# One slot of a two-stack transformer kernel: the output product in two halves, v's second projection in another bank, and new orders on three engines

## The chip, the cores and the metric

The kernel runs on one Trainium2 chip, on 8 cores, each core with one sequence of the batch and no traffic between them. The metric is the device time in microseconds of the slowest core.

## What is computed

`x` is 8 sequences of 256 tokens with 128 features. The reference adds half of a feed-forward and attention stack, then a memory layer with a recurrence over the tokens, then the same stack again with the same weights:

```python
x = x + 0.5 * stack(layernorm(x))
x = x + memory_layer(layernorm(x))
x = x + 0.5 * stack(layernorm(x))
```

A stack has 6 layers. With the first half of the features taken from the token itself and the second half from the token before it (`shift_tokens`), each layer does:

```python
qkv = shift_tokens(x) @ Wqkv                    # 128 -> 3 * 1024
q = l2norm(q) * qs;  k = l2norm(k) * ksc        # 16 heads of 64
q, k = rotary(q, scale), rotary(k, 1 / scale)
attn = softmax(8 * q @ k.T, within windows of 32, own and previous)
x = (attn @ v) @ Wo + shift_tokens(x)           # 1024 -> 128
x = gated_ffn(layernorm(shift_tokens(x))) + shift_tokens(x)
```

## The kernel before, in words

The residual stream lies in SBUF as features by tokens. A layer is cut into two halves of 128 tokens; one half of one layer is called a stream, and there are 24 of them (2 stacks, 6 layers, 2 halves). Each stack runs as a row of slots. In slot n the attention of stream n (`a` in the code), the feed-forward part of stream n-1 (`f`) and the projections of stream n+1 (`p`) are interleaved. The first slot of a stack has only `p`, the next `a` and `p`, ten have all three, one has `a` and `f`, the last only `f`. Between the stacks stands the memory layer with its scan, which the change does not touch.

The order in a slot is written out by hand, once for each engine, and each instruction waits for semaphores that count what others have finished. All eight banks of PSUM are in use: `bank_p` (two banks) takes the projections of q and k and their transposes, `bank_t` and `bank_m` the transposes of group 0 and 1, `bank_s` (two) the scores, `bank_o` (two) the outputs of attention and the hidden values of the feed-forward part. The 16 heads are handled in two groups of eight, numbered `u` = 0 and 1. The parts of a slot that the change and the prediction speak of are these:

- `project` (TensorE, L951): six products of 128 tokens by 512 columns, in the order q0, k0, v0, q1, k1, v1 (the digit is the group). `fill_bank` says in which bank each lands. `fill` (ScalarE) takes the square of q and k (L1162) or copies v to `v_rows` (L1154); `rotate` (VectorE, L1320 and L1324) multiplies q and k by the tables of the rotation; `square_sums` (L1332) and `clamp` (L1337) make the sums for the norms, `norms` (ScalarE, L1167 and L1170) the inverse roots. POOL adds the two products in `turn` (L1488) and scales the keys in `norm_keys` (L1494). `transpose_qk` (TensorE, L966) transposes q0, k0, q1 and k1, numbers 0 to 3, and `qk_out` (ScalarE, L1185) copies them out.
- `scores` (TensorE, L991), `score_maxima` (VectorE, L1346), `shift_scores` (L1352), `scale_scores` (POOL, L1482), `exps` (ScalarE, L1190), `probs_T` (TensorE, L1004), `probs_out` (ScalarE, L1201), `attend` (TensorE, L1021), `out_sums` and `out_norm` (VectorE, L1361 and L1366), `out_T` (TensorE, L1032), `out_out` (ScalarE, L1206): the attention of one group, in this order. `fill_masks` (ScalarE, L1195) writes the masks for the next slot's scores.
- `out_product` (TensorE, L1042): eight matmuls with the whole of Wo, each of 128 by 128, added up in 128 columns of `bank_m`. An f32 matmul shows in the trace as two instructions, so the eight stand there as 16.
- `residual` (VectorE, L1375 and L1376) adds the product to xs and makes fs; `means` (TensorE, L1053), `ffn_square`, `ffn_deviation` (ScalarE), `normalize` (VectorE) are the layer norm of the feed-forward part, and `hidden`, `gelus`, `gate`, `ffn_out` follow in the next slot. The last of them (VectorE, L1406 and L1408) writes xs, from which the projections two streams later start.

The copies of `v_rows` to their places in `v` are DMAs from SP's queue (L867), 7 or 8 for each group, with the loads of the next layers' weights between them. `keep_clock` issues spare matmuls on TensorE in slots that lack a part.

## Time and profile before

| | |
|---|---|
| Median of 3 runs | 837.57 us (836.94 to 838.21) |
| Profiled execution, its own time | 839.16 us |
| Its span, slowest core | 837.3 us (cores: 830.7 to 837.3) |
| TensorE busy | 733.7 us, 88% |
| VectorE busy | 598.0 us, 71% |
| ScalarE busy | 517.0 us, 62% |
| POOL busy | 343.5 us, 41% |
| Mean granted TensorE clock | 0.81 of full; 1.00 in the slots, 0.50 in the scan |

The profile is of one execution on the slowest of the 8 cores. The span runs from the first to the last instruction of that core; the execution's own time is 1.9 us longer. A busy share is an average over stages with different limits, and a matmul's end is modelled, so busy time on TensorE is no measure of how full it is; in the rows in order of time, the distance from start to start tells more. Such rows give start, length, engine, line, operation, what it writes and reads with the shapes, how many instructions were merged, and in brackets how long the engine was idle before and who released it.

### The profile page before, as it was taken

The page shows a single profiled execution, that of the slowest core. Times are in us where ns is not written, and L with a number is a line of the kernel's source. Part 1 is how long each engine was busy: PE and PEld are TensorE (multiplying, and loading weights), DVE is VectorE, ACT ScalarE, POOL GpSimd, SP SyncE. Part 2 cuts the span into 40 slices and gives each one's busy share as a digit, 9 for nine tenths or more (in the row PEclk, how much of TensorE's full clock was granted, in tenths as well). Part 3 has the DMA queues.
Part 4 walks back from the last instruction along what each step waited for, and adds up shares of the span by engine and source line. Part 5 has one row for each costly group of instructions (what it writes and reads, how often), then busy time and mean ns, then how long its engine had stood idle before and what let it go on. Part 6 is the DMA issues. An engine that isn't in the chain of part 4 may idle for free.

```text
span 837.3 us, 24472 instructions; the slowest of 8 cores (830.7 to 837.3 us)
## 1 busy us (share of the span) xinstructions
PE 733.7 (88%) x9157; PEld 522.4 (62%) x9157; DVE 598.0 (71%) x2134; ACT 517.0 (62%) x1244; POOL 343.5 (41%) x615
## 2 busy tenths in 40 slices
PE   6899999899998788888888888889799999899997
PEld 3466666666666466666666666664466666666666
DVE  4576667777772688888888888883577767767773
ACT  3577777777773644444444444443477777777773
POOL 2454544445455732233233222221444545444440
PEclk9799999999999855555555555556899999999999
DMA  5735453535360000000000000000344453535220
GB/s 145 200 104 133 126 146 98 139 102 145 96 175 31 1 0 1 1 0 2 1 1 0 2 0 1 1 1 6 78 110 130 108 148 97 162 98 138 73 57 9
DMA packets 45599, 59.96 MB, mean 72 GB/s; under 512 B 9004, under 2 KB 27560, under 8 KB 45480
## 3 DMA queue, kind: packets, MB, share of 16 engines
q1 hardware_dynamic: 45480, 58.38, 26.0%
q8 instruction: 73, 1.20, 0.6%
q14 instruction: 46, 0.38, 0.2%
HBM read 34.26 MB, written 0.13 MB: 41 GB/s over the span
## 4 chain that ended last, share of the span: by engine, by line
PE 37%; DVE 22%; ACT 19%; issue 12%; SPq 5%; POOL 4%; DMA 2%; ACTq 0%; DVEq 0%; POOLq 0%
PE bank_p L951 6%; DVE poly L538 6%; PE bank_m L1042 5%; SPq L867 5%; PE bank_o L655 5%; PE bank_p L966 4%; DVE res L570 4%; DVE cap L597 3%; ACT L1273 3%; ACT res L678 3%; ACT v_rows L1154 3%; DVE bank_o L531 3%; PE bank_o L1021 2%; PE bank_m L1053 2%; PE bank_t L1004 2%
## 5 line engine op out<-in xcount | busy, mean ns | idle before, releaser
L655 PE MATMUL bank_o<-terms,ones 128*128 128x40 f32 x512 | 165.4, 424 | 35.2 <-POOL terms L773 25.4
L655 PEld LDWEIGHTS bank_o<-terms,ones 128*128 128x128 f32 x512 | 128.1, 311 | 86.7 <-POOL terms L773 61.6
L1488 POOL TENSOR_TENSOR turned<-prod 128x512 f32<-128x512 f32 x96 | 120.4, 1274 | 51.5 <-DVE prod L1324 51.5
L773 POOL TENSOR_TENSOR terms<-fac 128x20 f32<-128x20 f32 x254 | 56.9, 224 | 178.3 <-DVE fac L542 177.1
L951 PE MATMUL bank_p<-wqkv,xs 128*128 128x512 f32 x240 | 123.6, 629 | 5.4 <-DVE prod L1324 3.5
L685 ACT ACTIVATE w_rows<-cap,res 128x20 f32<-128x20 f32 x256 | 80.0, 312 | 71.4 <-DVE cap L597 70.1
L1482 POOL TENSOR_TENSOR diff<-diff,rnorm 128x512 f32<-128x512 f32 x48 | 50.1, 1044 | 135.5 <-DVE diff L1352 135.5
L678 ACT ACTIVATE res<-res 128x1 f32<-128x1 f32 x256 | 51.9, 203 | 78.4 <-DVE res L570 78.4
L1320 DVE TENSOR_TENSOR prod<-bank_p,rots 128x512 f32<-128x512 f32 x96 | 65.6, 683 | 33.0 <-ACT sq L1162 32.7
L1494 POOL TENSOR_TENSOR turned<-turned,rnorm 128x512 f32<-128x512 f32 x48 | 50.1, 1044 | 71.4 <-ACT rnorm L1170 67.7
L951 PEld LDWEIGHTS bank_p<-wqkv,xs 128*128 128x128 f32 x240 | 42.8, 195 | 51.0 <-issue 28.9
L1162 ACT ACTIVATE sq<-bank_p 128x512 f32<-128x512 f32 x96 | 56.8, 592 | 26.4 <-PE bank_p L951 23.8
L538 DVE TENSOR_TENSOR_SCAN poly<-w_rows,bank_o 128x40 f32<-128x40 f32 x256 | 60.4, 236 | 8.8
L966 PE MATMUL bank_p<-const,turned 128*128 128x128 f32 x384 | 56.5, 282 | 10.4 <-ACT v_rows L1154 7.1
L1324 DVE TENSOR_TENSOR prod<-bank_p,rots 128x512 f32<-128x512 f32 x96 | 65.2, 679 | 0.0
L597 DVE TENSOR_TENSOR_SCAN cap<-res 128x2 f32<-128x2 f32 x255 | 50.7, 199 | 19.0 <-ACT res L678 0.3
L1332 DVE TENSOR_REDUCE ssq<-sq 128x8 f32<-128x512 f32 x96 | 61.7, 665 | 0.0
L1021 PEld LDWEIGHTS bank_o<-v,probT 64*32 64x32 f32 x3072 | 33.8, 106 | 37.5 <-issue 35.7
L966 PEld LDWEIGHTS bank_p<-const,turned 128*128 128x128 f32 x384 | 43.9, 144 | 18.3 <-ACT v_rows L1154 13.9
L570 DVE TENSOR_TENSOR_SCAN res<-w_rows,poly 128x10 f32<-128x10 f32 x256 | 45.6, 178 | 8.9
L1042 PE MATMUL bank_m<-oT,wo 128*128 128x128 f32 x384 | 48.8, 280 | 0.0
L531 DVE TENSOR_TENSOR bank_o<-res,carry 128x4 f32<-128x4 f32 x256 | 41.9, 164 | 9.0 <-PE bank_o L655 8.3
(230 smaller groups left out, 1385.5 us busy)
## 6 DMA issues: line engine op xcount, KB each, us to landing
v<-v_rows SPq DMA_DIRECT2D x360, 65.0 KB
wqkv<-in_w_qkv SPq DMA_DIRECT2D x36, 512.0 KB, 4.7
wo<-in_w_o SPq DMA_DIRECT2D x12, 512.0 KB, 5.9
w<-in_w SPq DMA_DIRECT2D x12, 341.0 KB
scale_in<-in_scales SPq DMA_DIRECT2D x12, 128.0 KB, 3.5
w<-in_w SPq DMA_DIRECT2D x12, 128.0 KB
const<-in_consts SPq DMA_DIRECT2D x2, 256.0 KB, 8.2
w<-in_w SPq DMA_DIRECT2D x12, 42.5 KB
```

The lines of the kernel that those rows point to most:

```text
L531: dve.tensor_tensor(bank_o[t % 2][:, BY_CARRY:BY_CARRY + 32].rearrange("p (a b) -> p a b", b=16)[:, :, 0:8:4], g.res[:, (t - 1) % 4, U_AT: ...
L538: dve.tensor_tensor_scan(g.poly[:, t % 2, :], w_row, bank_o[t % 2][:, 0:ROW], 0.0, ALU.mult, ALU.add).then_inc(scan_ready, 1)
L570: dve.tensor_tensor_scan(now[:, RESULT_AT:], w_row[:, 0:RESULTS], g.poly[:, t % 2, SLOTS - 1:ROW:SLOTS], 0.0, ALU.mult, ALU.add).then_inc( ...
L597: dve.tensor_tensor_scan(g.cap[:, :], now[:, ONE_AT:TWICE_P + 1:TWICE_P - ONE_AT], now[:, ROOT_AT:X_AT + 1:X_AT - ROOT_AT], HUGE, ALU.mult ...
L655: pe.matmul(bank_o[t % 2][:, 0:ROW], g.ones[:, :], g.terms[:, t, :], start=True, stop=True).then_inc(coef_full, 1)
L678: act.activation(now[:, ROOT_AT:ROOT_AT + 1], now[:, TAU_AT:TAU_AT + 1], ACT.Sqrt).then_inc(root_done, 1)
L685: act.activation(g.w_rows[:, t % (2 * STEPS), :].rearrange("p (a b) -> p a b", b=SLOTS)[:, :, 1:3], g.cap[:, 1:2].unsqueeze(2).to_broadcas ...
L951: pe.matmul(fill_bank[i][:, :], xs[:, HALF * j:HALF * j + HALF], wqkv[:, p, at:at + GROUP], start=True, stop=True).then_inc(proj_full, 1)
L966: last = pe.transpose(bank_p[n % 2][:, 128 * c:128 * c + 128], turned[:, n, 128 * c:128 * c + 128], ident)
L1042: last = pe.matmul(bank_m[:, 0:HALF], wo[:, p, c, :], oT[:, s % 2, c, :], start=(c == 0), stop=(c == PAIRS - 1))
L1320: dve.tensor_tensor(prod[:, n % 2, 0, :].rearrange("p (h d) -> p h d", d=HEAD_DIM), bank, c_table, ALU.mult).then_inc(prod_done, 1)
L1488: pool.tensor_tensor(turned[:, n, :], prod[:, n % 2, 0, :], prod[:, n % 2, 1, :], ALU.add).then_inc(turned_done, 1)
```

## The change

`v`'s second projection goes to `bank_m` and no longer to `bank_p[0]`; the product goes to `bank_t` and no longer to `bank_m`, and is issued in two halves of four matmuls that add up in the same columns. The waits follow the banks. In the slot, TensorE, ScalarE and VectorE get new orders; POOL and SP keep theirs. The number and shapes of all matmuls, activations, vector instructions and DMAs stay, but for four spare matmuls fewer in the slot without a projection.

```diff
-        fill_bank = [bank_p[0], bank_p[1], bank_t, bank_p[0], bank_p[1], bank_p[0]]
+        fill_bank = [bank_p[0], bank_p[1], bank_t, bank_p[0], bank_p[1], bank_m]
...
                 elif i == 2:
                     if s % STREAMS:
                         pe.wait_ge(pt_done, count(2, s - 1, 0))
+                elif i == 5:
+                    if s % STREAMS:
+                        pe.wait_ge(pt_done, count(2, s - 1, 1))
...
             def transpose_qk(s, n):
                 u, kind = divmod(n, 2)
                 if n == 0:
-                    pe.wait_ge(v_done, count(2, s, 1))
+                    pe.wait_ge(prod_done, count(8, s, 5))
...
                 wait(pe, ot_done, count(2, s - 1, u))
                 if u:
                     wait(pe, x_ready, 2 * s)
+                else:
+                    wait(pe, fs_done, count(2, s - 1, 1))
...
             def out_T(s, u):
-                if u == 0 and (s + 1) % STREAMS:
-                    pe.wait_ge(v_done, count(2, s + 1, 0))
+                if (s + 1) % STREAMS:
+                    pe.wait_ge(v_done, count(2, s + 1, u))
...
-            def out_product(s):
+            def out_product(s, u):
                 layer, p, j = place(s)
-                if j == 0:
+                if j == 0 and u == 0:
                     pe.wait_ge(wo_in[p], 16 * (layer // 2 + 1))
-                pe.wait_ge(ot_done, count(2, s, 1))
-                wait(pe, x_ready, 2 * s)
-                for c in range(PAIRS):
-                    last = pe.matmul(bank_m[:, 0:HALF], wo[:, p, c, :], oT[:, s % 2, c, :], start=(c == 0), stop=(c == PAIRS - 1))
-                last.then_inc(f_full, 1)
+                pe.wait_ge(ot_done, count(2, s, u))
+                for c in range(GROUP_PAIRS * u, GROUP_PAIRS * (u + 1)):
+                    last = pe.matmul(bank_t[:, 0:HALF], wo[:, p, c, :], oT[:, s % 2, c, :], start=(c == 0), stop=(c == PAIRS - 1))
+                if u:
+                    last.then_inc(f_full, 1)
...
                     if a is not None:
                         out_T(a, 1)
-                        keep_clock(pe, 8 * alone, SPARE_STACK)
+                        keep_clock(pe, 4 * alone, SPARE_STACK)
```

One move on VectorE stands further ahead in the slot than the rows below:

```diff
                         gate(f)
-                    if a is not None:
-                        score_maxima(a, 1)
                     if f is not None:
                         ffn_out(f)
                     if a is not None:
+                        score_maxima(a, 1)
                         shift_scores(a, 1)
```

**TensorE, a slot with all three parts, from the first projection on.** Before:

```order
L951 MATMUL bank_p<-wqkv,xs 128x512 x2
L1021 MATMUL bank_o<-v,probT 32x65 x32
L1004 MATMUL bank_m<-const,prob 128x128 x4
L951 MATMUL bank_t<-wqkv,xs 128x512
L951 MATMUL bank_p<-wqkv,xs 128x512 x2
L1021 MATMUL bank_o<-v,probT 32x65 x32
L1032 MATMUL bank_t<-const,o 128x128 x4
L951 MATMUL bank_p<-wqkv,xs 128x512
L1032 MATMUL bank_m<-const,o 128x128 x4
L966 MATMUL bank_p<-const,turned 128x128 x4
L1042 MATMUL bank_m<-oT,wo 128x128 x8
```

With the change:

```order
L954 MATMUL bank_p<-wqkv,xs 128x512 x2
L954 MATMUL bank_t<-wqkv,xs 128x512
L1026 MATMUL bank_o<-v,probT 32x65 x32
L1009 MATMUL bank_m<-const,prob 128x128 x4
L954 MATMUL bank_p<-wqkv,xs 128x512 x2
L1037 MATMUL bank_t<-const,o 128x128 x4
L1026 MATMUL bank_o<-v,probT 32x65 x32
L954 MATMUL bank_m<-wqkv,xs 128x512
L1046 MATMUL bank_t<-oT,wo 128x128 x4
L1037 MATMUL bank_m<-const,o 128x128 x4
L969 MATMUL bank_p<-const,turned 128x128 x4
L1046 MATMUL bank_t<-oT,wo 128x128 x4
```

v0 (the projection into `bank_t`) stands ahead of the first `attend` (64 by 65 products into `bank_o`), out_T of group 0 ahead of the second; v1 goes to `bank_m`; the first four matmuls of the product stand ahead of out_T of group 1, the last four behind the transposes of q.

**ScalarE, the same slot, from the first square on.** Before:

```order
L1162 ACTIVATE sq<-bank_p 128x512
L1190 ACTIVATE prob<-diff 128x512
L1162 ACTIVATE sq<-bank_p 128x512
L1201 ACTIVATE probT<-bank_m 128x512
L1154 ACTIVATE v_rows<-bank_t 128x8x64
L1162 ACTIVATE sq<-bank_p 128x512
L1195 ACTIVATE bank_s<-mask 128x1024
L1162 ACTIVATE sq<-bank_p 128x512
L1206 ACTIVATE oT<-bank_t 128x512
L1167 ACTIVATE nlog<-ssq 128x16
L1170 ACTIVATE rnorm<-nlog,const 128x16
L1154 ACTIVATE v_rows<-bank_p 128x8x64
```

With the change:

```order
L1168 ACTIVATE sq<-bank_p 128x512 x2
L1196 ACTIVATE prob<-diff 128x512
L1160 ACTIVATE v_rows<-bank_t 128x8x64
L1201 ACTIVATE bank_s<-mask 128x1024
L1207 ACTIVATE probT<-bank_m 128x512
L1168 ACTIVATE sq<-bank_p 128x512
L1173 ACTIVATE nlog<-ssq 128x16
L1176 ACTIVATE rnorm<-nlog,const 128x16
L1212 ACTIVATE oT<-bank_t 128x512
L1168 ACTIVATE sq<-bank_p 128x512
L1160 ACTIVATE v_rows<-bank_m 128x8x64
L1212 ACTIVATE oT<-bank_m 128x512
```

The exponential of group 1 and the copy of its transposes move behind the square of k0 and behind the mask fill; `norms(0)` (nlog and rnorm) and the copy oT of group 0 move ahead of the square of k1.

**VectorE, the same slot, from the first reciprocal on.** Before:

```order
L1361 RECIPROCAL rsum<-bank_o 128x8
L1332 TENSOR_REDUCE ssq<-sq 128x8
L1366 TENSOR_TENSOR o<-bank_o,rsum 128x2x4x64
L1332 TENSOR_REDUCE ssq<-sq 128x8
L1320 TENSOR_TENSOR prod<-bank_p,rots 128x512
L1324 TENSOR_TENSOR prod<-bank_p,rots 128x512
L1361 RECIPROCAL rsum<-bank_o 128x8
L1337 SCALAR_TENSOR_TENSOR ssq<-ssq,shift_row 128x16
L1366 TENSOR_TENSOR o<-bank_o,rsum 128x2x4x64
L1320 TENSOR_TENSOR prod<-bank_p,rots 128x512
L1324 TENSOR_TENSOR prod<-bank_p,rots 128x512
```

With the change:

```order
L1366 RECIPROCAL rsum<-bank_o 128x8
L1371 TENSOR_TENSOR o<-bank_o,rsum 128x2x4x64
L1337 TENSOR_REDUCE ssq<-sq 128x8 x2
L1342 SCALAR_TENSOR_TENSOR ssq<-ssq,shift_row 128x16
L1325 TENSOR_TENSOR prod<-bank_p,rots 128x512
L1329 TENSOR_TENSOR prod<-bank_p,rots 128x512
L1366 RECIPROCAL rsum<-bank_o 128x8
L1371 TENSOR_TENSOR o<-bank_o,rsum 128x2x4x64
L1325 TENSOR_TENSOR prod<-bank_p,rots 128x512
```

The product that makes o of group 0 stands right behind its reciprocal and ahead of both square sums, and the first clamp (L1342 now) ahead of the rotation of q1.

## Rows read from the trace of the kernel before

**Rows 1.** Busy time by engine in one steady slot; columns in the first row.
```profile
core 4: us, PE busy (x) PEld busy (x) DVE busy (x) ACT busy (x) POOL busy (x), PEclk, DMA share, GB/s
110.35:130.11 19.76, 18.15 (x338) 12.79 (x338) 14.31 (x32) 15.43 (x30) 10.37 (x9) 1.00 0.60 162
```

**Rows 2.** Order of time, TensorE, same slot; start, length, engine, line, operation.
```profile
111.15 1.98 PE L951 MATMUL bank_p<-wqkv,xs 128*128 128x512 f32 x4
113.05 0.86 PE L1021 MATMUL bank_o<-v,probT 64*32 64x65 f32 x64
113.84 0.66 PE L1004 MATMUL bank_m<-const,prob 128*128 128x128 f32 x4
114.34 1.02 PE L951 MATMUL bank_t<-wqkv,xs 128*128 128x512 f32 x2
115.20 1.88 PE L951 MATMUL bank_p<-wqkv,xs 128*128 128x512 f32 x4
117.01 0.86 PE L1021 MATMUL bank_o<-v,probT 64*32 64x65 f32 x64
117.80 0.66 PE L1032 MATMUL bank_t<-const,o 128*128 128x128 f32 x4
118.52 1.13 PE L951 MATMUL bank_p<-wqkv,xs 128*128 128x512 f32 x2
119.48 0.60 PE L1032 MATMUL bank_m<-const,o 128*128 128x128 f32 x4
120.33 0.65 PE L966 MATMUL bank_p<-const,turned 128*128 128x128 f32 x4 [0.25 <-ACT v_rows L1154]
120.87 2.02 PE L1042 MATMUL bank_m<-oT,wo 128*128 128x128 f32 x16
122.73 1.04 PE L966 MATMUL bank_p<-const,turned 128*128 128x128 f32 x8
123.60 0.48 PE L1053 MATMUL bank_m<-fs,const 128*128 128x128 f32 x2
```

**Rows 3.** Order of time, ScalarE, same slot.
```profile
119.23 0.31 ACT L1170 ACTIVATE rnorm<-nlog,const 128x16 f32<-128x16 f32 x1
119.68 0.60 ACT L1154 ACTIVATE v_rows<-bank_p 128x512 f32<-128x512 f32 x1
120.18 0.59 ACT L1206 ACTIVATE oT<-bank_m 128x512 f32<-128x512 f32 x1
```

**Rows 4.** Order of time, VectorE, same slot.
```profile
112.93 0.69 DVE L1320 TENSOR_TENSOR prod<-bank_p,rots 128x512 f32<-128x512 f32 x1 [1.12 <-ACT sq L1162]
...
115.33 0.20 DVE L1361 RECIPROCAL rsum<-bank_o 128x8 f32<-128x8 f32 x1
...
121.72 0.20 DVE L1337 SCALAR_TENSOR_TENSOR ssq<-ssq,shift_row 128x16 f32<-128x16 f32 x1
122.93 0.28 DVE L1375 TENSOR_TENSOR fs<-xs,bank_m 64x128 f32<-64x128 f32 x1 [1.01 <-PE bank_m L1042]
```

**Rows 5.** Order of time, POOL, same slot.
```profile
111.89 1.04 POOL L1482 TENSOR_TENSOR diff<-diff,rnorm 128x512 f32<-128x512 f32 x1 [2.68 <-DVE diff L1352]
...
120.61 2.50 POOL L1488 TENSOR_TENSOR turned<-prod 128x512 f32<-128x512 f32 x2
```

**Rows 6.** Order of time, last slot with attention, ScalarE and VectorE.
```profile
815.98 0.69 DVE L1346 TENSOR_REDUCE smax<-bank_s 128x8 f32<-128x512 f32 x1
...
824.12 0.60 ACT L1206 ACTIVATE oT<-bank_m 128x512 f32<-128x512 f32 x1 [0.50 <-PE bank_m L1032]
...
826.86 0.28 DVE L1375 TENSOR_TENSOR fs<-xs,bank_m 64x128 f32<-64x128 f32 x1 [3.49 <-PE bank_m L1042]
```

**Rows 7.** Order of time, first slot of the second stack, POOL and VectorE.
```profile
589.20 2.50 POOL L1488 TENSOR_TENSOR turned<-prod 128x512 f32<-128x512 f32 x2
...
589.95 0.56 DVE L1337 SCALAR_TENSOR_TENSOR ssq<-ssq,shift_row 128x16 f32<-128x16 f32 x1
...
591.84 1.04 POOL L1494 TENSOR_TENSOR turned<-turned,rnorm 128x512 f32<-128x512 f32 x1
```

More of the change, by code:

```diff
@@ L1101, in _ @@
                         project(p, 1)
+                        project(p, 2)
                     if a is not None:
@@ L1106, in _ @@
                     if p is not None:
-                        project(p, 2)
                         project(p, 3)
@@ L1110, in _ @@
                     if a is not None:
+                        out_T(a, 0)
                         attend(a, 1)
-                        out_T(a, 0)
                     if p is not None:
@@ L1115, in _ @@
                     if a is not None:
+                        out_product(a, 0)
                         out_T(a, 1)
-                        keep_clock(pe, 8 * alone, SPARE_STACK)
+                        keep_clock(pe, 4 * alone, SPARE_STACK)
                     if p is not None:
@@ L1120, in _ @@
                     if a is not None:
-                        out_product(a)
+                        out_product(a, 1)
                     if p is not None:
@@ L1242, in _ @@
                         fill(p, 0)
+                        fill(p, 1)
                     if a is not None:
@@ L1245, in _ @@
                     if p is not None:
-                        fill(p, 1)
+                        fill(p, 2)
+                    if a is not None and (a + 1) % STREAMS:
+                        fill_masks(a)
                     if a is not None:
@@ L1249, in _ @@
                     if p is not None:
-                        fill(p, 2)
                         fill(p, 3)
-                    if a is not None and (a + 1) % STREAMS:
-                        fill_masks(a)
-                    if p is not None:
-                        fill(p, 4)
+                        norms(p, 0)
                     if a is not None:
@@ L1258, in _ @@
                     if p is not None:
-                        norms(p, 0)
+                        fill(p, 4)
                         fill(p, 5)
@@ L1374, in residual @@
                 dve.wait_ge(f_full, count(4, s, 0))
-                dve.tensor_tensor(fs[0:64, t:t + HALF], xs[0:64, t:t + HALF], bank_m[0:64, 0:HALF], ALU.add).then_inc(fs_done, 1)
-                dve.tensor_tensor(fs[64:128, t + 1:t + HALF + 1], xs[64:128, t + 1:t + HALF + 1], bank_m[64:128, 0:HALF], ALU.add)\
+                dve.tensor_tensor(fs[0:64, t:t + HALF], xs[0:64, t:t + HALF], bank_t[0:64, 0:HALF], ALU.add).then_inc(fs_done, 1)
+                dve.tensor_tensor(fs[64:128, t + 1:t + HALF + 1], xs[64:128, t + 1:t + HALF + 1], bank_t[64:128, 0:HALF], ALU.add)\
                     .then_inc(fs_done, 1)
@@ L1438, in _ @@
                         out_sums(a, 0)
+                        out_norm(a, 0)
                     if p is not None:
                         square_sums(p, 0)
-                    if a is not None:
-                        out_norm(a, 0)
-                    if p is not None:
                         square_sums(p, 1)
+                        clamp(p, 0)
                         rotate(p, 2)
@@ L1447, in _ @@
                         out_sums(a, 1)
-                    if p is not None:
-                        clamp(p, 0)
-                    if a is not None:
                         out_norm(a, 1)
```

## The prediction

> **What bounds the kernel now.** I read the stretches by engine first, then one slot on every engine, then the ends of the two stacks. The change touches the 24 slots of attention only; the scan between the stacks is left as it is. One steady slot, from one write of xs to the next, is 19.76 us [rows 1]. No engine is busy all of it, so the slot is bounded by a chain that changes engine. I cut it in two. From the residual (L1375, 122.93) to the first projection of the next slot (L951) the chain runs through means, square, logarithm, table load, GELU and ffn_out, and the change alters nothing there that anything waits for: VectorE's second maxima only move behind the write of xs. From the first projection (111.15) to the means (123.60) it is TensorE's own row: 12.45 us [rows 2]. Call 111.15 zero.
>
> In that stretch TensorE starts a group where the last one lets it. The steps, from start to start [rows 2]: q0 and k0 1.90, attend 0.79, four transposes 0.50 (113.84 to 114.34), v0 0.86, q1 and k1 1.81, attend 0.79, out_T(0) 0.72 until v1, v1 0.96, out_T(1) 0.85, transposes of q 0.54, product 1.86, eight transposes 0.87. A group of four transposes needs 0.50, and v1 some 0.90, so out_T(0) holds 0.22 of waiting (v1 goes to bank_p0, where VectorE still rotates q1) and out_T(1) some 0.35 (the next transposes wait for v_rows, 119.68 plus 0.60 [rows 3]). The rest, 11.9 us, is work. At the end the product starts at 120.87, the residual at 122.93, and the means 0.67 after it [rows 2, 4]. TensorE could have taken the means at 123.60 as well: both end together.
>
> **The change on TensorE, walked with those steps.** q0, k0 start at 0, v0 at 1.90, attend(0) at 2.76, probs_T(1) at 3.55, q1 and k1 at 4.05, out_T(0) at 5.86, attend(1) at 6.36, v1 at 7.15, the first half of the product (half of 1.86, 0.93) at 8.05, out_T(1) at 8.98, the q transposes at 9.48, and TensorE is ready for the second half at 10.02. The second half waits for the copy oT(1): ScalarE starts it 0.70 after the transposes (119.48 to 120.18 [rows 2, 3]), so at 9.68, until 10.28. How long after such a copy the residual comes is read where TensorE stood waiting, in the last slot: copy 824.12 plus 0.60, residual at 826.86, 2.14 us for the whole product [rows 6], hence 1.21 for half. The residual starts at 11.49; it was 11.78 (122.93). TensorE itself: second half at 10.33, plus 0.93, plus 0.87 for eight transposes, 12.13; residual plus 0.67, 12.16. The means come at 12.16 where they came at 12.45. **Gain 0.29 us a slot.** The product's 0.93 us is not removed: it moves into the time in which VectorE and ScalarE make o and v_rows, and the two waits, 0.57 together, become one of 0.31.
>
> **Covers that this needs, each with its slack.** (a) The second group's scores: maxima(1), 0.69 long [rows 6], is now behind xs, so POOL's scaling, which started at 0.74, starts near 1.45 and ends at 2.5 (1.04 long [rows 5]) and the exponential, behind k0's square, ends at 3.2; probs_T(1) asks at 3.55. Moving v0 ahead of attend(0) covers it. Slack 0.3. (b) o(0) for out_T(0): VectorE starts to rotate at 1.78 (112.93, released by ScalarE's first square), steps 0.60 per product (112.93 to 115.33 in four), so reciprocal at 4.2 and o at 4.4 to 5.1, asked at 5.86 [rows 3, 4]. (c) The mask fill now stands ahead of the copy of probs_T(1) on ScalarE, which ends near 5.3; attend(1) asks at 6.36. (d) ScalarE then has q1's square (from 5.7, since the sums of q0 come after o(0)), the two norm operations (0.6; the second, 119.23, is 0.31), oT(0), k1's square, v_rows. oT(0) ends at 7.7, asked at 8.05. v1 starts at 7.15 and its copy 1.16 after that (118.52 to 119.68), 8.31 to 8.91; out_T(1) asks at 8.98. **This is the tight one: 0.02 after the 0.05 that a copy takes to reach TensorE** [rows 2, 3]. (e) VectorE: the same instructions as before from the reciprocal to the second clamp, 6.39 us (115.33 to 121.72), begin at 4.2, and add some 0.3 of waits between a reciprocal and its product and for q1's square: clamp at 10.9, done by 11.1. The residual is asked for at 11.49; slack 0.35 [rows 4]. (f) SP's queue: v0's copy ends a microsecond sooner, so the moves of v rows start sooner, and attend(0) asks 0.86 later than before. Nothing there becomes late. The weights of v are asked for 1.3 us sooner, but their issue stands a slot ahead. Costed at nothing.
>
> **Ends of the stacks.** In the slot with only a projection, norm_keys(1) at 591.84 is what the last transposes wait for, and it waits for POOL's two turns of 589.20 (2.50) [rows 7]. With norms(0) ahead of the square of k1, norm_keys(0) is 1.2 us sooner, both turns end near 590.5, and norm_keys(1) waits for its norm instead, near 591.2: 0.63 sooner, twice, **1.3 us**. In the slot with attention but no projection, maxima(1) behind xs costs its 0.7 to 0.8 on the chain (nothing covers it), and the half product gives back 0.93: **0.2 us, twice, 0.4**. The four fewer clock keepers sit in a wait that stays.
>
> **Sum.** 22 slots have both attention and projection: 22 x 0.29 = 6.4; with 1.3 and 0.4, 8.1 us. The profiled execution took 839.16, so 831.1; the median of the runs is 837.57, 1.6 below it, so 829.5. Bounds of the terms: per slot no less than 0 while the covers hold, and no more than 0.4 (the wait for oT(1) gone as well would need a copy that starts before its transposes end); the ends between 0 and 2.
>
> **The busy share.** TensorE is busy 18.15 of 19.76 us but its weight loads only 12.79 [rows 1]. [...]
>
> **Rivals.**
> *A, the tight cover breaks.* ScalarE has five operations between the clamp of the first group and v_rows(1). If they slip by more than 0.02 us, out_T(1), the copy, the second half and the residual slip with them one for one; at 0.3 the slots gain nothing and only the ends are left: 837.6 less 1.7, 835.9. For it: the slack is smaller than what I can read. Against: back to back copies start 0.50 apart, less than the 0.60 that I added up. Chance 0.14.
> *B, slower: VectorE's second clamp waits for POOL.* The clamp reads two SBUF tensors. At 589.95 it took 0.56 us and ended with the first of POOL's turns (589.20 plus 1.25); at 121.72 it took 0.20, ending at 121.92 where POOL's turn (120.61 plus 1.25) ended at 121.86 [rows 4, 5, 7]. In the new order the last turn runs from 9.8 to 11.05 and the clamp comes at 10.9, so it waits 0.15, and the residual is not touched. If POOL is late by 0.7 or more (norm_keys(0) stands ahead of both turns and waits for ScalarE's norm), the clamp waits a whole turn: it ends near 12.2, the residual starts at 12.24 against 11.78 now, 0.46 x 22 = 10.1 slower, less 1.7 from the ends: 846.0. It is slower from a clamp end past 11.75 on. Against: POOL is idle from 5.7 to 7.1 in the new order, so it starts the group on time. Chance 0.08. The Trainium skill, SBUF — State Buffer, SBUF: two separate sides, says that VectorE and GpSimd lock a shared port pair for a whole instruction, and that two SBUF inputs are enough to need it; by that rule the loser waits it out in full, and the clamp's row at 589.95 agrees.
> *C, more: TensorE has slack.* If the stretch is a chain of latencies and not TensorE's work, the half product is worth all of its 0.93: 22 x 0.93 = 20.5, with the ends 22.2: 815.4. Against: rows 2, group after group without a gap. Chance 0.05.
> The forecast itself, a gain of 4.5 to 10.5 us in all, has 0.73.
>
> **Numbers.** What a measurement of this kernel can tell from no change is 0.2%, 1.7 us, so faster means below 835.9. Faster is the forecast, C and a third of A: 0.73 + 0.05 + 0.05 = 0.83. The rest of A is within 0.2%: 0.09. B is slower: 0.08. The range runs from 827.0, the slots at 0.4, to 835.5, which takes in the part of A that still gains; B, C and the rest of A are left out, about 2 in 10.
>
> **What would show it.** After the change: residual to first projection unchanged; first projection to the residual 11.5 instead of 11.8, to the means 12.2 instead of 12.45; TensorE without a wait until out_T(1) starts near 9.0; one wait of about 0.3 ahead of the second half product; no wait for v_rows ahead of the q transposes; the second clamp ended by 11.1; norm_keys(1) of the first slot 0.6 sooner. The prediction is wrong if out_T(1) waits for v_rows (A), if the residual starts right behind the clamp (B), or if some group of TensorE between 0 and 9 waits at all.

## The result, and the profile after

The changed kernel takes 829.25 us, median of 4 runs, against 837.89 us for the kernel before in the same comparison: a ratio of 0.990, 95% interval 0.9881 to 0.9918. One run, 846.0 us, was disturbed (two cores of one die ran at a lower clock) and is left out of the ratio; the others lie between 828.32 and 830.74. The profiled execution took 828.81 us, its slowest core spans 827.0 us (cores 822.6 to 827.0), where it was 837.3.

The page of the changed kernel, busy time by engine:

```profile
PE 724.8 (88%) x9149; PEld 523.6 (63%) x9149; DVE 604.1 (73%) x2134; ACT 514.4 (62%) x1244; POOL 343.3 (42%) x615
```

Nothing here tells of a gain of 1%: no engine's share moved by more than two points. The stretch of one steady slot on the slowest core, from one write of xs to the next (columns as in rows 1), and TensorE's row in that slot:

```profile
110.56:130.16 19.60, 18.01 (x338) 13.00 (x338) 14.66 (x32) 15.49 (x30) 10.41 (x9) 1.00 0.60 163
```

```profile
111.35 1.98 PE L954 MATMUL bank_p<-wqkv,xs 128*128 128x512 f32 x4
113.16 1.02 PE L954 MATMUL bank_t<-wqkv,xs 128*128 128x512 f32 x2
114.11 0.86 PE L1026 MATMUL bank_o<-v,probT 64*32 64x65 f32 x64
114.91 0.65 PE L1009 MATMUL bank_m<-const,prob 128*128 128x128 f32 x4
115.40 1.88 PE L954 MATMUL bank_p<-wqkv,xs 128*128 128x512 f32 x4
117.12 0.60 PE L1037 MATMUL bank_t<-const,o 128*128 128x128 f32 x4
117.65 0.86 PE L1026 MATMUL bank_o<-v,probT 64*32 64x65 f32 x64
118.44 1.13 PE L954 MATMUL bank_m<-wqkv,xs 128*128 128x512 f32 x2
119.40 1.05 PE L1046 MATMUL bank_t<-oT,wo 128*128 128x128 f32 x8
120.29 0.61 PE L1037 MATMUL bank_m<-const,o 128*128 128x128 f32 x4
120.74 0.60 PE L969 MATMUL bank_p<-const,turned 128*128 128x128 f32 x4
121.59 1.16 PE L1046 MATMUL bank_t<-oT,wo 128*128 128x128 f32 x8 [0.25 <-ACT oT L1212]
122.59 1.04 PE L969 MATMUL bank_p<-const,turned 128*128 128x128 f32 x8
123.46 0.47 PE L1058 MATMUL bank_m<-fs,const 128*128 128x128 f32 x2
```

Take 111.35 as zero and read the starts against rows 2. From there to the means it is 12.11 us, where it was 12.45. Eleven groups follow without a wait, and one wait is left: 0.25 us ahead of the second half product. Before, one bracket of the same length stood ahead of the q transposes [rows 2], and a second wait, 0.22 us ahead of v1, had none: only the distances from start to start gave it away. The other engines in the same slot, in order of time, ScalarE, VectorE and POOL:

```profile
118.35 0.58 ACT L1212 ACTIVATE oT<-bank_t 128x512 f32<-128x512 f32 x1
118.83 0.58 ACT L1168 ACTIVATE sq<-bank_p 128x512 f32<-128x512 f32 x1
119.60 0.60 ACT L1160 ACTIVATE v_rows<-bank_m 128x512 f32<-128x512 f32 x1 [0.19 <-PE bank_m L954]
120.94 0.60 ACT L1212 ACTIVATE oT<-bank_m 128x512 f32<-128x512 f32 x1 [0.74 <-PE bank_m L1037]
```

```profile
122.31 0.17 DVE L1342 SCALAR_TENSOR_TENSOR ssq<-ssq,shift_row 128x16 f32<-128x16 f32 x1
122.79 0.28 DVE L1380 TENSOR_TENSOR fs<-xs,bank_t 64x128 f32<-64x128 f32 x1 [0.30 <-PE bank_t L1046]
```

```profile
119.52 1.28 POOL L1488 TENSOR_TENSOR turned<-prod 128x512 f32<-128x512 f32 x1
121.18 1.27 POOL L1488 TENSOR_TENSOR turned<-prod 128x512 f32<-128x512 f32 x1 [0.38 <-DVE prod L1329]
```

v_rows(1) waits 0.19 us for its projection and is done at 8.85; the residual stands 0.30 us behind the clamp, released by TensorE, as it should be.

**All slots.** I measured two distances in every slot on all 8 cores: from the first write of xs to the residual, and from the residual to the next write of xs. The second is 7.17 us on average before and 7.16 after. The first has a median of 12.57 us before and 12.24 after, and is shorter by 0.33, within 0.01, in nearly every one of the 20 steady slots.

**Last slot with attention**, second stack: VectorE's maxima of group 1, ScalarE's last oT, the residual (against rows 6):

```profile
807.47 0.69 DVE L1351 TENSOR_REDUCE smax<-bank_s 128x8 f32<-128x512 f32 x1
...
816.57 0.28 DVE L1380 TENSOR_TENSOR fs<-xs,bank_t 64x128 f32<-64x128 f32 x1 [2.60 <-PE bank_t L1046]
```

The last layer writes `x` in place of xs, here at 806.71, so the distance is 9.86 us; it was 9.98. In the first stack the same slot was something else. Before, on core 4, TensorE in order of time:

```profile
251.79 0.28 PE L321 MATMUL bank_p<-mask,identb 128*128 128x256 bf16 x1
253.95 0.72 PE L321 MATMUL bank_p<-mask,identb 128*128 128x256 bf16 x5 [1.88 <-issue]
```

In the middle of a row of clock keepers TensorE stood still for 1.88 us, waiting for nothing that the profile shows. The slot took 12.86 us there and 10.5 to 11.9 on the other cores. In the changed kernel it takes 9.86 to 11.09.

**First slot of the second stack**, POOL and VectorE (against rows 7):

```profile
582.54 2.49 POOL L1488 TENSOR_TENSOR turned<-prod 128x512 f32<-128x512 f32 x2
585.73 1.04 POOL L1494 TENSOR_TENSOR turned<-turned,rnorm 128x512 f32<-128x512 f32 x1 [0.70 <-ACT rnorm L1176]
```

```profile
584.48 0.58 DVE L1342 SCALAR_TENSOR_TENSOR ssq<-ssq,shift_row 128x16 f32<-128x16 f32 x1
```

norm_keys(1) now waits for its norm. From VectorE's first rotation to the last transposes it is 9.94 us; it was 10.67.

**Where the 10.3 us between the two slowest cores went.** 20 slots times 0.33, 6.6; the two last slots with attention 2.99 and 0.12; all from the last residual of stack 1 to the first of stack 2, 0.72 (349.86 to 349.14); the start, 0.2; against them other stalls of TensorE, 0.4 more than before. Sum 10.2. This compares one core with one other: the distance between the two stacks' residuals alone is 347.3 to 351.1 us by core before and 348.0 to 349.4 after, so only the 6.6 of the steady slots, which is the same on all cores, is firm. The medians are 8.6 apart: the profiled execution before, 839.16, lay above its median, and its slowest core had the longest stall of the eight in that last slot.

### The profile page after: what moved, and what is told of

Its sections match the earlier page's. It is cut to its first block, busy times and chain, and to the rows that moved or that the text cites. A ratio compares the mean times of both kernels' runs of the same rounds, so it can differ in the third digit from the quotient of the medians.

```text
span 827.0 us, 24466 instructions; the slowest of 8 cores (822.6 to 827.0 us)
## 1 busy us (share of the span) xinstructions
PE 724.8 (88%) x9149; PEld 523.6 (63%) x9149; DVE 604.1 (73%) x2134; ACT 514.4 (62%) x1244; POOL 343.3 (42%) x615
## 4 chain that ended last, share of the span: by engine, by line
PE 47%; DVE 22%; ACT 17%; issue 10%; POOL 3%; DMA 1%; POOLq 0%; ACTq 0%; SPq 0%; DVEq 0%
PE bank_p L954 10%; PE bank_t L1046 6%; DVE poly L538 6%; PE bank_o L655 5%; PE bank_o L1026 4%; DVE res L570 4%; DVE cap L597 4%; ACT res L678 3%; ACT L1278 3%; PE bank_m L954 3%; DVE bank_o L531 3%; PE bank_m L1058 2%; PE bank_p L969 2%; PE bank_t L954 2%; DVE fac L542 2%
## 5 line engine op out<-in xcount | busy, mean ns | idle before, releaser
L954 PE MATMUL bank_p<-wqkv,xs 128*128 128x512 f32 x192 | 95.8, 621 | 1.7 <-DVE prod L1329 0.6
L1046 PEld LDWEIGHTS bank_t<-oT,wo 128*128 128x128 f32 x384 | 48.2, 191 | 22.6 <-ACT oT L1212 14.2
L969 PE MATMUL bank_p<-const,turned 128*128 128x128 f32 x384 | 54.8, 275 | 7.0 <-POOL turned L1494 4.7
L1046 PE MATMUL bank_t<-oT,wo 128*128 128x128 f32 x384 | 53.3, 282 | 6.0 <-ACT oT L1212 6.0
L954 PEld LDWEIGHTS bank_p<-wqkv,xs 128*128 128x128 f32 x192 | 33.8, 197 | 31.0 <-issue 18.6
```

The source lines that it names most:

```text
L954: pe.matmul(fill_bank[i][:, :], xs[:, HALF * j:HALF * j + HALF], wqkv[:, p, at:at + GROUP], start=True, stop=True).then_inc(proj_full, 1)
L969: last = pe.transpose(bank_p[n % 2][:, 128 * c:128 * c + 128], turned[:, n, 128 * c:128 * c + 128], ident)
L1046: last = pe.matmul(bank_t[:, 0:HALF], wo[:, p, c, :], oT[:, s % 2, c, :], start=(c == 0), stop=(c == PAIRS - 1))
```

## The experiments

My theory: from the first projection to the means the slot is TensorE's own work and the waits in it; the first half of the product fills the time in which v_rows(1) is copied; every cover holds. The rivals were A (the cover on ScalarE breaks), B (the clamp waits for POOL) and C (a chain of latencies, in which TensorE has slack). "Slot" below is the median distance from xs to the residual in the steady slots: 12.57 before, 12.24 with the change. Ratios are to the kernel before, in the same call. The edits are to the changed kernel, unless the text says otherwise.

### The product in one piece again, still in its new bank

```diff
                     if a is not None:
-                        out_product(a, 0)
                         out_T(a, 1)
...
                     if a is not None:
+                        out_product(a, 0)
                         out_product(a, 1)
```

> The changed kernel with all eight matmuls of the product behind the transposes of q0, both halves together; everything else as in the change. Theory (the half product fills TensorE's wait for o and v_rows): out_T(1) would be free to start near 8.0 us after the first projection but waits for v_rows until 8.9; its copy ends near 10.15, and the whole product puts the residual 2.14 behind it, at 12.3 instead of 11.44: 0.85 slower in each of 22 slots, 0.9 in each of the two slots without a projection, together 20 us, 849. Rival C (the stretch is a chain of latencies with slack on TensorE, the halves worth all of their 0.93 and the other moves nothing): 0.93 x 24 = 22 us. Rival D (the halves are not what gains, the bank and the orders are): within 2 us of the changed kernel.

Measured: ratio 0.9996 (0.9976 to 1.0017), slot 12.62. Slower than the change by 0.38 a slot, not by 0.85. TensorE on core 3:

```profile
115.29 1.12 PE L954 MATMUL bank_m<-wqkv,xs 128*128 128x512 f32 x2
117.10 0.66 PE L1037 MATMUL bank_m<-const,o 128*128 128x128 f32 x4 [0.69 <-ACT v_rows L1160]
117.60 0.60 PE L969 MATMUL bank_p<-const,turned 128*128 128x128 f32 x4
118.03 1.95 PE L1046 MATMUL bank_t<-oT,wo 128*128 128x128 f32 x16
```

v1 starts at 7.09 as in the change, and then TensorE waits 0.69 us for v_rows. This is the hole that the first half fills. The other part of my expectation was wrong: I let the whole product wait for oT(1), but its first half needs oT(0) alone and runs while oT(1) is being copied, so the 16 go through in one piece from 9.83. The new orders without the half in its place are worth nothing: 12.62 against 12.57.

### Only the halves, in the kernel before

```diff
-            def out_product(s):
+            def out_product(s, u):
...
-                for c in range(PAIRS):
-                    last = pe.matmul(bank_m[:, 0:HALF], ...
+                for c in range(GROUP_PAIRS * u, GROUP_PAIRS * (u + 1)):
+                    last = pe.matmul(bank_t[:, 0:HALF], ...
...
                     if a is not None:
+                        out_product(a, 0)
                         out_T(a, 1)
...
-                        out_product(a)
+                        out_product(a, 1)
```

The waits follow the bank, and the slot without a projection has four spare matmuls fewer, as in the change.

> The kernel before with the product in two halves in the other bank and no other move: v1 stays in the bank of q1 and all orders of ScalarE and VectorE stay. Theory: the first half (0.93) stands ahead of out_T(1) and pushes it by as much as it saves behind it, since out_T(1) had to wait for nothing but its own 0.1: residual at 11.76 instead of 11.78, nothing in the 22 slots; the two slots without a projection gain up to 0.9 each: 835.5 to 837.5, ratio 0.997 to 1.000 to the kernel before. Rival C: 0.9 a slot, 817.

Measured: ratio 1.0001 (0.9986 to 1.0015), slot 12.51, the last slot 10.27. In the slots as expected, 0.06 less than before. In the last slot I was wrong: 0.29 longer, not shorter, since there the first half waits for oT(0), whose transposes stand behind attend(1) in the old order, and pushes out_T(1) back (TensorE stands 0.69 us for oT(0) at 824.24). TensorE on core 4 in a steady slot:

```profile
113.46 1.98 PE L951 MATMUL bank_p<-wqkv,xs 128*128 128x512 f32 x4
...
120.84 1.13 PE L951 MATMUL bank_p<-wqkv,xs 128*128 128x512 f32 x2
121.80 1.05 PE L1043 MATMUL bank_t<-oT,wo 128*128 128x128 f32 x8
122.69 0.60 PE L1034 MATMUL bank_m<-const,o 128*128 128x128 f32 x4
...
123.98 1.16 PE L1043 MATMUL bank_t<-oT,wo 128*128 128x128 f32 x8 [0.25 <-ACT oT L1209]
```

v1 starts at 7.38 here (113.46 is zero), at 7.09 in the change; the first half at 8.34 and 8.05; out_T(1) at 9.23 and 8.94. The 0.29 us that the new orders save ahead of v1 arrive at the end only if the half fills the wait behind it, and the half gains nothing without them. The two runs together say it: orders alone -0.05, halves alone 0.06, both 0.33.

### v1 back in bank_p0

```diff
-        fill_bank = [..., bank_p[0], bank_p[1], bank_m]
+        fill_bank = [..., bank_p[0], bank_p[1], bank_p[0]]
```

The waits go back with the bank.

> The changed kernel with v's second projection back in the bank of q1, and its waits with it. Theory: v1 waits until VectorE has rotated q1, which ends at 7.7 us after the first projection; it started at 7.09. Everything behind it on TensorE shifts by 0.67, 22 slots, 14.7 us, 844; the q0 transposes no longer have their bank before v_rows is copied, but that is ready by then. Rival D: the bank costs nothing because VectorE ends in time; within 2 us of the changed kernel.

Measured: ratio 1.0031 (1.0010 to 1.0051), slot 12.90, 0.66 more. TensorE on core 0:

```profile
120.60 1.12 PE L951 MATMUL bank_p<-wqkv,xs 128*128 128x512 f32 x2 [0.61 <-DVE prod L1326]
```

The wait is for the rotation of q1 on VectorE. v1 starts at 7.77, where the change has 7.09 and the kernel before had 7.37 [rows 2]: in the new order that rotation starts 2.25 us after the reciprocal of group 0 (115.53 to 117.78), where it was 1.86 (115.33 to 117.19). The clamp that now stands ahead of it is 0.10 of that; the rest is longer steps between the reciprocal, o and the square sums. The other bank is what pays for that order. The step was as expected (0.67), the total was not: the ratio is 0.013 above that of the change, some 11 us, and 22 times 0.66 would be 14.5. The last slot of the first stack took 9.86 us on every core of this run, without a stall; the rest of the difference was not traced.

### The maxima of group 1 ahead of xs again

```diff
+                    if a is not None:
+                        score_maxima(a, 1)
                     if f is not None:
                         ffn_out(f)
                     if a is not None:
-                        score_maxima(a, 1)
                         shift_scores(a, 1)
```

> The changed kernel with the second group's score maxima back ahead of the write of xs on VectorE. Theory: in the 20 slots with all three parts nothing changes, since VectorE is idle ahead of xs and TensorE asks for the second group's probabilities only at 3.55; in the two slots without a projection nothing covers the 0.7, so 1.4 us faster, 827.8, ratio 0.988 to the kernel before. Rival E: the move had kept VectorE free for xs and it costs 0.2 or more a slot, 4 us slower than the changed kernel.

Measured: ratio 0.9904 (0.9883 to 0.9926), slot 12.24, last slot of stack 2 9.09. Both distances are as expected: the maxima are covered in the steady slots and cost 0.77 us where no projection follows. Two such slots are 1.5 us, less than the interval of the ratio is wide, so the total does not show it.

### One more operation on ScalarE ahead of v_rows(1)

Twice, with 128 by 128 and with 128 by 512 (shown):

```diff
                         fill(p, 4)
+                        if a is not None:
+                            act.activation(extra[:, 0:512], const[:, 0:512], ACT.Copy)
                         fill(p, 5)
```

> The changed kernel with one more ScalarE instruction, a copy of 128 by 128 that nothing reads, behind the square of k1 and ahead of v_rows(1), in the 22 slots with attention and projection. It should hold ScalarE some 0.2 to 0.25 us. ScalarE is idle 0.19 there in the changed kernel, and the v_rows copy is ready 0.04 ahead of out_T(1). Theory (the tight cover holds with 0.23 of room): nothing to 0.05 a slot, 829 to 830.5. Rival A (the cover already binds): 0.2 a slot, 4.5 us slower, 834.

> The same with a copy of 128 by 512, which should hold ScalarE 0.55 us. Theory: all beyond 0.23 goes to the residual one for one: 0.32 x 22 = 7 us slower than the changed kernel, 836.5; in the trace out_T(1) waits for v_rows by that much. Rival A: all 0.55, 12 us, 841. If TensorE's row were not what the residual hangs on: nothing.

Measured: with 128, ratio 0.9897 (0.9874 to 0.9920), slot 12.24; with 512, 0.9928 (0.9899 to 0.9957), slot 12.46. The second, on core 3, ScalarE and TensorE (first projection at 110.32):

```profile
118.27 0.63 ACT L1267 ACTIVATE extra<-const 128x512 f32<-128x512 f32 x1
118.80 0.59 ACT L1161 ACTIVATE v_rows<-bank_m 128x512 f32<-128x512 f32 x1
```

```profile
119.44 0.66 PE L1038 MATMUL bank_m<-const,o 128*128 128x128 f32 x4
```

v_rows starts at 8.48, not at 8.25, and out_T(1) at 9.12, not at 8.94. So ScalarE really sets out_T(1) once it is late, as A says, and all of what is late arrives at the residual (0.22). But it takes more than the 0.02 us that I had given it: the small copy, which moves its successor by 0.31, is free, and the large one, which moves it by 0.53, costs 0.22. I had expected 0.32, since I took the bracket of 0.19 ahead of v_rows for ScalarE's room. From start to start the room is larger: with the large copy ScalarE takes its next operation at 7.95, and v_rows started at 8.25, 0.30 later. The 0.53 less this 0.30 is the 0.23 by which v_rows is late.

### One more operation on POOL ahead of the second group's turns

128 by 400, then 128 by 512 (shown):

```diff
                         norm_keys(p, 0)
+                        if a is not None:
+                            pool.tensor_tensor(extra[:, 0:512], const[:, 0:512], const[:, 0:512], ALU.add)
                         turn(p, 2)
```

> The changed kernel with one more POOL instruction, an addition of 128 by 400 from SBUF (some 1.0 us) that nothing reads, between norm_keys(0) and the turn of q1, in the 22 slots. It moves the last turn from 9.83 to 10.5 after the first projection, so that it runs when VectorE's second clamp starts at 10.96. Rival B's mechanism (the clamp waits for POOL's instruction to end): clamp ends near 11.75 instead of 11.13, residual near 11.8 instead of 11.44, 0.36 a slot, 8 us slower, 837. Without such a lock: POOL's turn is late but nobody asks for it until the last transposes, so the clamp ends at 11.13 and the time stays within 1 us of the changed kernel.

> As the run with a POOL addition of 128 by 400, but of 128 by 512 (1.27 us instead of 0.85). The smaller one held the second clamp until 11.5 us after the first projection, just ahead of the residual at 11.44. Rival B's mechanism: POOL's last turn now ends near 11.95, the clamp with it, and the residual comes at 11.9 to 12.0 instead of 11.44: 0.45 to 0.55 a slot, 10 to 12 us slower than the changed kernel, 840. Without it: as the changed kernel.

Measured: with 400 the slot stays at 12.24 (the timed runs scatter from 834.7 to 863.3, and there is no ratio); with 512, ratio 0.9937 (0.9916 to 0.9958), slot 12.43. With 512 on core 2 (first projection at 113.64), POOL and VectorE:

```profile
121.81 1.04 POOL L1514 TENSOR_TENSOR extra<-const 128x512 f32<-128x512 f32 x1
122.81 2.50 POOL L1489 TENSOR_TENSOR turned<-prod 128x512 f32<-128x512 f32 x2
```

```profile
124.61 0.73 DVE L1343 SCALAR_TENSOR_TENSOR ssq<-ssq,shift_row 128x16 f32<-128x16 f32 x1
125.27 0.27 DVE L1381 TENSOR_TENSOR fs<-xs,bank_t 64x128 f32<-64x128 f32 x1
```

The clamp starts at 10.97 as in the change, but takes 0.73 us instead of 0.17, and ends at 125.34; POOL's turns end at 125.31. The residual starts right behind it, at 11.63 instead of 11.44. With 400 elements the turns end at 125.27 and the clamp, 0.55 long, at 125.30, on core 6 with a first projection at 113.78: 11.52, and the residual starts at 11.45. So the clamp does wait for POOL, as B says. What it costs was over-estimated in both expectations (0.36 and 0.45 to 0.55 a slot, measured 0 and 0.19): the extra add took 0.85 and 1.04 us, not the 1.0 and 1.27 that I had put down, and part of it fell into the 0.38 us for which POOL was idle between its turns. The turns end at 11.49 and 11.67, where they ended at 11.10.

### attend(0) twice

```diff
-                for c in range(GROUP_PAIRS):
+                for c in (list(range(GROUP_PAIRS)) * (1 if u else 2)):
```

> The changed kernel with the 32 matmuls of attend(0) issued twice in each slot, the same results written again: 0.79 us more work for TensorE at 2.8 us after the first projection. Theory (TensorE's own work fills the stretch up to out_T(1)): all of it arrives at the residual, less what the wait of v1 and the 0.1 gaps take: 0.65 to 0.79 in 22 slots and 0.4 to 0.8 in two, 15 to 19 us slower, 845 to 848. Rival C (TensorE has slack, the chain is latency): less than 0.3 a slot, under 836.

Measured: ratio 1.0193 (1.0159 to 1.0228), 857.12 us; slot 12.87. TensorE on core 5:

```profile
119.45 1.49 PE L1026 MATMUL bank_o<-v,probT 64*32 64x65 f32 x128
120.87 0.66 PE L1009 MATMUL bank_m<-const,prob 128*128 128x128 f32 x4
```

The doubled group takes 1.42 us to the next one, 0.62 more than before, and the median slot is 0.63 longer: all of it arrives, though it is put in 8.7 us ahead of the residual. TensorE has no slack behind it. Alone this does not rule out C, since the projections of q1 and k1, and with them every chain through the other engines, are pushed back too; what speaks against C directly is that the halves alone gave 0.06 a slot and the whole change 0.33, where C has 0.93. The total is some 24 us and not 14 (22 times 0.63); I had expected 15 to 19. Single steady slots of a core are longer by 3.7 to 9.7 us in all, the two last slots with attention by some 2, and the start of the kernel by some 3 (medians over the cores). In the steady slots these are for the most part stalls of TensorE "for issue".

### v0 back behind the transposes of the probabilities

```diff
                         project(p, 1)
-                        project(p, 2)
                     if a is not None:
                         attend(a, 0)
...
+                        project(p, 2)
                         project(p, 3)
```

> The changed kernel with v's first projection back behind the transposes of the second group's probabilities, everything else as in the change. Theory: attend(0) starts at 1.9, the transposes wait for the exponential until 3.29 (they stood at 3.56 behind v0), and q1 and k1 come at 4.65 instead of 4.05: 0.6 in each of 22 slots, 13 us slower than the changed kernel, 843. Rival D (where v0 stands does not matter): as the changed kernel.

Measured: ratio 1.0067 (1.0043 to 1.0091), slot 12.98, 0.74 more. TensorE on core 0:

```profile
112.31 0.66 PE L1009 MATMUL bank_m<-const,prob 128*128 128x128 f32 x4 [0.53 <-ACT prob L1196]
```

The wait is for the exponential of group 1, which comes late because its maxima stand behind xs. I had expected 0.60.

### v0, the maxima and the first part of ScalarE's order back together

The two edits above, and ScalarE's exponential and probability copy of group 1 in their old places:

```diff
                         fill(p, 0)
+                    if a is not None:
+                        exps(a, 1)
+                    if p is not None:
                         fill(p, 1)
                     if a is not None:
-                        exps(a, 1)
+                        probs_out(a, 1)
                     if p is not None:
                         fill(p, 2)
                     if a is not None and (a + 1) % STREAMS:
                         fill_masks(a)
-                    if a is not None:
-                        probs_out(a, 1)
```

> The changed kernel with the whole front of the slot as before: v0 behind the transposes, the score maxima of the second group ahead of xs, and ScalarE's exponential and copy of the second group ahead of the square of k0 and the mask fill. What is left of the change is v1's bank, the halves, and the orders from q1 on. Theory: the moves in the front only cover each other, so a slot with both parts is as in the changed kernel within 0.05 us, and the two slots without a projection gain the 0.78 that the maxima cost: 827 to 829, ratio 0.987 to 0.990. Rival D: the front moves carry part of the gain, 0.1 to 0.3 a slot slower than the changed kernel.

Measured: ratio 0.9887 (0.9872 to 0.9903), slot 12.25, last slot of stack 2 9.09. All as expected. The moves at the front of the slot gain nothing in the steady slots; v0's only covers what moving the maxima exposes. This version has the lowest ratio of all, but its interval overlaps the change's.

### VectorE's old order from the reciprocal on

```diff
                         out_sums(a, 0)
-                        out_norm(a, 0)
                     if p is not None:
                         square_sums(p, 0)
+                    if a is not None:
+                        out_norm(a, 0)
...
                         square_sums(p, 1)
-                        clamp(p, 0)
                         rotate(p, 2)
...
                         out_sums(a, 1)
+                    if p is not None:
+                        clamp(p, 0)
+                    if a is not None:
                         out_norm(a, 1)
```

> The changed kernel with VectorE's order from the reciprocal on as before (square sums around o(0), the first clamp behind the rotation of q1), TensorE and ScalarE as in the change. Theory: ScalarE's norms now wait for a clamp that ends at 7.5 instead of 6.5, and the copy oT(0), the square of k1 and v_rows(1) stand behind them: first half of the product 8.65 instead of 8.05, out_T(1) at 9.65 instead of 8.94, 0.7 in each of 22 slots, 15 us slower than the changed kernel, 845. Rival D (VectorE's order is free, it has slack): as the changed kernel.

Measured: ratio 1.0082 (1.0060 to 1.0103), slot 12.94, 0.70 more. ScalarE and TensorE on core 4 (first projection at 114.43):

```profile
121.94 0.22 ACT L1173 ACTIVATE nlog<-ssq 128x16 f32<-128x16 f32 x1 [1.80 <-DVE ssq L1342]
```

```profile
123.13 1.13 PE L1046 MATMUL bank_t<-oT,wo 128*128 128x128 f32 x8 [0.48 <-ACT oT L1212]
```

ScalarE's new order puts the norms of group 0 ahead of oT(0); with the old clamp it stands 1.80 us behind VectorE, the first half of the product waits for oT(0), and everything after it is late.

## Why the prediction held, and where it did not

**The walk.** Predicted and measured starts: out_T(0) 5.86 and 5.77, v1 7.15 and 7.09, first half 8.05 and 8.05, out_T(1) 8.98 and 8.94, second half 10.33 and 10.24, residual 11.49 and 11.44, means 12.16 and 12.11. No start is off by more than 0.1; the largest differences are the pairs of projections (v0 starts at 1.81, not 1.90, and out_T(0) 1.72 after q1, not 1.81), and v0 itself takes 0.95, not 0.86, which makes up for one of them. The waits became one, as said: the step from the q transposes to the second half is 0.85, 0.31 more than the 0.54 that the transposes need. The gain was 0.33 a slot on all cores, predicted 0.29.

**The terms.** In the 20 steady slots 6.6 us came, where 22 times 0.29 was 6.4. Slot 0 of the second stack, one of the 22, shows no gain between the two slowest cores: 12.38 us from its first projection to the residual, 12.27 before. Its first two projections took 2.85 us instead of 2.47. By stretches, the end of the slot ahead and these two, in the changed kernel, and then these two before (columns as in rows 1):

```profile
590.00:593.20 3.20, 2.06 (x68) 1.85 (x69) 1.75 (x3) 0.63 (x1) 1.04 (x1) 0.50 0.54 153
593.20:596.10 2.90, 2.90 (x7) 1.39 (x6) 0.41 (x2) 1.20 (x2) 1.04 (x1) 0.66 0.03 6
```

```profile
599.50:602.00 2.50, 2.50 (x14) 0.97 (x19) 0.31 (x2) 1.42 (x3) 1.04 (x1) 0.76 0.00 0
```

TensorE comes from a stretch with waits at half the clock (0.50) and gets the full one inside the projections. A mean of 0.66 over 2.90 us means 1.97 us at the lower level; before it was 0.76 over 2.50 us, 1.2 us. The 0.77 us more at half speed cost the 0.38. I had treated this slot like the others. But the clock there is not a cost of the change: over the 8 cores the two projections take 1.88 to 3.62 us before and 2.35 to 3.62 after, and the distance to the residual 11.69 to 13.29 (median 13.0) and 11.82 to 13.41 (median 12.3). In this slot the clock scatters by more than the gain. The first slots were to give 0.63 each; the second stack's gave 0.73, and the first stack's is lost in the scatter of its start (the first residual comes anywhere from 39.5 to 44.5 us, by core). The last slots were to give 0.2 each; the second stack's gave 0.12, and the first stack's 1.0 by the medians of the cores (11.1 to 10.1) and 3 between the two slowest. **This one was not in the sum at all**: I had read the last slot in stack 2 only, and not looked whether its twin took the same time. Its stall "for issue" stood in the trace before, for 1.88 us. That 8.1 came so near to 8.6 is in part luck: about 1 us of the measured gain is in no term, and the start, slot 0 of the second stack and the distance between the stacks differ from core to core by more than the terms that I had for them.

**The covers.** (a) holds, and its price without one is 0.77 in the last slot and 0.74 with v0 moved back. (b) to (d) hold as walked. The copy v_rows(1) ended at 8.85 and out_T(1) started at 8.94, about as tight as I had it, but ScalarE did not set that: v1 did (the bracket names bank_m). ScalarE could take v_rows some 0.3 us before v1 released it, by the run with the large copy. There I had added lengths where steps apply, as the argument against A itself said. (e) holds: the clamp ended at 11.13, predicted 11.1, and stayed 0.31 us ahead of the residual. I had 0.15 us of waiting for POOL in it; it took 0.17, as long as the first clamp of the slot (at 117.68, with POOL idle), so no wait shows, and POOL's last turn ended at 11.10.

**The rivals.** A's mechanism exists once ScalarE is late by more than some 0.3 us (the large copy), not by 0.02. B's exists too: with POOL's last turn 0.39 us late the clamp waits and the slot stays as it is, with 0.57 it costs 0.19 a slot (the two adds; the row at 584.48, 0.58 us long, shows the wait in the changed kernel as well). B was priced at 0.46 a slot for a whole turn, which no run put in. The rule of the Trainium skill (SBUF — State Buffer, SBUF: two separate sides), that the loser of the shared port waits a whole instruction out, agrees with the clamp's 0.73 us, which end 0.03 us behind POOL's turns. C is refuted by the size of the gain, 0.33 a slot and 0.06 for the halves alone instead of 0.93, and the doubled attend, 0.62 us put in and 0.63 out, finds no slack on TensorE from there on. The Trainium skill (Perfetto Trace Analysis, Identifying the Most-Contended Engine) has TensorE's headroom judged by the busy share of its weight loads, among other measures. They are busy 13.00 of 19.60 us here, which would leave a third of the slot, and still TensorE had no room in this stretch; the measurement decides.

**What I had not said.** That the parts need each other. Undone one at a time they cost 0.38 (the half's place), 0.66 (v1's bank), 0.70 (VectorE's order) and 0.74 (v0's place), 2.5 us together for a gain of 0.33: each new order exposes a wait that another part covers. What the 0.33 is made of I can only bound: 0.28 of it arises ahead of v1 (7.37 to 7.09, where the walk had 7.15), which the halves let through; the remaining 0.05 is within the scatter of single steps.

## What to carry to other kernels

Walk the bounding engine from start to start: distances between starts show waits that have no bracket, and they predicted every group here to a tenth of a microsecond. Splitting the last product pays when the first part falls into a wait and something ahead of it gets shorter too; alone, either did nothing. Undoing parts one by one does not price them where they cover each other; test the smallest set that stands by itself (here maxima, v0 and the first part of ScalarE's order), and look at every slot of a kind, not at one of them.

## What the runs showed of the hardware

**TensorE stalls that nothing in the profile explains.** In both kernels TensorE stands for 0.2 to 1.9 us "for issue" in the middle of a row of equal matmuls, in a few slots, other ones in each kernel and not the same on every core. The changed kernel on its slowest core:

```profile
48.95 0.41 PE L994 MATMUL bank_s<-k,q 64*32 64x64 f32 x18
50.81 0.71 PE L994 MATMUL bank_s<-k,q 64*32 64x64 f32 x46 [1.45 <-issue]
```

Outside the memory layer these stalls of more than 0.15 us add up to 0.4 to 4.0 us a core before and 0.8 to 3.2 after. In the doubled attend, with 64 more matmul instructions a slot, they are 6.0 to 11.5 us a core, and in the last slot of stack 1 they go with about 1 us of this change's 8.6. What causes them was not tested. A difference of 1 us between two versions of such a kernel may be no more than that.

**POOL's operations on two tensors are not of one price.** With 128 by 512 elements an add of a constant to itself took 1.04 us, and so did the multiplication of the keys or the scores by a broadcast column; a turn, which adds two different products, took 1.27. The add of a constant to itself took 0.85 with 128 by 400.
